# Axial attention on one core: q and k stored column by column within chunks of eight rows, own operands and v stores regrouped to match

### Which function is being tuned?

```python
q, k, v = (conv1x1(w, ln(x)).reshape(n, 16, 16, H, W) for w in (wq, wk, wv))   # n = 4 images, 16 heads of 16 channels
qk  = einsum('nhcij,nhciw->nhijw', q, k) / 16        # "own": a 128x128 matrix of scores for each image row i
qrq = einsum('nhcij,chjw->nhijw', q, rq) / 16        # "relative": for each column j, all rows i against a table
krk = einsum('nhcij,chjw->nhijw', k, rk) / 16
weight = softmax(qk + Gq * qrq + Gk * krk, axis=3)
out = einsum('nhijw,nhciw->nhcij', weight, Gv1 * v) + einsum('nhijw,chjw->nhcij', weight, Gv2 * rv)
x = x + conv1x1(wo, out)
# then layer norm, gate, top 8 tokens per expert, two-layer experts, scatter-add
```

### Which lines change?

Within a chunk of 8 rows, q and k now lie in DRAM as `8 * column + row` in place of `128 * row + column`. ScalarE writes that order when it copies a result of `project` out of PSUM. The relative operand of a partition is then read in 8 runs of 1 KB, where it was 64 runs of 128 B, and the moving operand of a relative matmul has 8 neighbouring elements in a row where each had stood 128 B apart. One DMA brings the q and k of a row group's 8 own rows, so a half unit takes 4 loads in place of 8; the own weights and the own moving operand are now read 32 B apart where they were contiguous. A row group owns 8 neighbouring rows of each 32, and with that each piece covers other rows (`row_of`, `piece`). A v store writes runs of four rows (2 KB) in place of one (512 B).

```diff
@@ project, ScalarE
-                    at = (j // 4) * BANK
-                    act.activation(qk_out[u][:, j % 4, at:at + BANK], qk_ps[:, j % 4], ACT.Copy).then_inc(qk_read, 1)
+                    at = (j // 4) * ROWS // 2
+                    act.activation(qk_out[u][:, j % 4, :].rearrange("o (w i) -> o i w", i=ROWS)[:, at:at + ROWS // 2, :],
+                                   qk_ps[:, j % 4].rearrange("o (i w) -> o i w", w=W), ACT.Copy).then_inc(qk_read, 1)
@@ attend
-        qk = [s.sb(f"qk{b}", [P, IU, JG]) for b in range(2)]
-        own = [s.sb(f"own{b}", [P, 2, HROWS // G, W]) for b in range(2)]
+        qk = [s.sb(f"qk{b}", [P, IU // ROWS, JG, ROWS]) for b in range(2)]
+        own = [s.sb(f"own{b}", [P, 2, W, ROWS]) for b in range(2)]
+        def row_of(p, r):
+            return HROWS * (p // (PIECES // 2)) + ROWS * (2 * (p % 2) + r // HR) + HR * (p % (PIECES // 2) // 2) + r % HR
+        def piece(tile, p):
+            first = row_of(p, 0) - row_of(p, 0) % (2 * ROWS)
+            at = HR * (p % (PIECES // 2) // 2)
+            if len(tile.shape) == 2:
+                return tile[:, first:first + 2 * ROWS].rearrange("w (x r) -> w x r", x=2)[:, :, at:at + HR]
+            return tile[:, first:first + 2 * ROWS, :].rearrange("w (x r) j -> w x r j", x=2)[:, :, at:at + HR, :]
@@ load_qk
-                    sp.dma_start(qk[k % 2][32 * g:32 * g + 32, :, :],
-                                 d["qk"][bass.ds(h * 32, 32), pixel:pixel + IU * W].rearrange("r (i w) -> r i w", w=W)[:, :, g * JG:(g + 1) * JG])...
+                    sp.dma_start(qk[k % 2][32 * g:32 * g + 32, :, :, :].rearrange("r b j i -> r b (j i)"),
+                                 d["qk"][bass.ds(h * 32, 32), pixel:pixel + IU * W].rearrange("r (b g x) -> r b g x", g=G, x=ROWS * JG)[:, :, g, :])...
@@ load_own
-                for t in range(2):
-                    for g in range(G):
-                        rows = d["qk"][bass.ds(h * 32 + t * HD, HD), pixel:pixel + HROWS * W].rearrange("r (a x) -> r a x", a=HROWS // 16)
-                        sp.dma_start(own[half][32 * g:32 * g + HD, t, :, :].rearrange("r (a i) w -> r a (i w)", i=4),
-                                     rows[:, :, 4 * g * W:(4 * g + 4) * W]).then_inc(own_loaded[half], 16)
+                for g in range(G):
+                    sp.dma_start(own[half][32 * g:32 * g + HD, :, :, :].rearrange("r t w i -> r t (w i)"),
+                                 d["qk"][bass.ds(h * 32, 32), pixel + g * CHUNK:pixel + (g + 1) * CHUNK].rearrange("(t r) x -> r t x", t=2)).then_inc(own_loaded[half], 16)
@@ store of att_v
-                    sp.dma_start(att_v_out[...].rearrange("c (x g) w -> c x g w", g=G)[:, :, g, :],
-                                 att_v[a][32 * g:32 * g + HD, :, :, :].rearrange("c b r w -> c (b r) w"))...
+                    sp.dma_start(att_v_out[...].rearrange("c (b g r) w -> c b g (r w)", b=2, g=G)[:, :, g, :],
+                                 att_v[a][32 * g:32 * g + HD, :, :, :].rearrange("c b r w -> c b (r w)"))...
@@ relative matmul, own matmul, v matmul
-                ... rs[32 * g:32 * g + 32, j, :], qk[v % 2][32 * g:32 * g + 32, :, j],
+                ... rs[32 * g:32 * g + 32, j, :], qk[v % 2][32 * g:32 * g + 32, :, j, :],
-                ... own[half][32 * g:32 * g + 32, 1, at, :], own[half][32 * g:32 * g + 32, 0, at, :],
+                ... own[half][32 * g:32 * g + 32, 1, :, at], own[half][32 * g:32 * g + 32, 0, :, at],
-                        i = 16 * b + 4 * r + g
+                        i = 16 * b + 4 * g + r
@@ sums and normalising take piece(tile, k) for tile[:, k * PR:(k + 1) * PR]; exponentials and additions take row_of for p * PR + r
```

More of the change, by code:

```diff
@@ L175 @@
 GROUPS = CHALF * ROWS
+G = 4
 class LayerNorm:
@@ L383 @@
 BUFS = 4
-G = 4
 JG = W // G
@@ L469, in load_qk @@
                 for g in range(G):
-                    sp.dma_start(qk[k % 2][32 * g:32 * g + 32, :, :],
-                                 d["qk"][bass.ds(h * 32, 32), pixel:pixel + IU * W].rearrange("r (i w) -> r i w", w=W)[:, :, g * JG:(g + 1) * JG]).then_inc(qk_loaded[k % 2], 16)
+                    sp.dma_start(qk[k % 2][32 * g:32 * g + 32, :, :, :].rearrange("r b j i -> r b (j i)"),
+                                 d["qk"][bass.ds(h * 32, 32), pixel:pixel + IU * W].rearrange("r (b g x) -> r b g x", g=G, x=ROWS * JG)[:, :, g, :]).then_inc(qk_loaded[k % 2], 16)
             def load_own(h, k, half):
                 pixel = (k // HU) * PIX + (k % HU) * IU * W + half * HROWS * W
-                for t in range(2):
-                    for g in range(G):
-                        rows = d["qk"][bass.ds(h * 32 + t * HD, HD), pixel:pixel + HROWS * W].rearrange("r (a x) -> r a x", a=HROWS // 16)
-                        sp.dma_start(own[half][32 * g:32 * g + HD, t, :, :].rearrange("r (a i) w -> r a (i w)", i=4),
-                                     rows[:, :, 4 * g * W:(4 * g + 4) * W]).then_inc(own_loaded[half], 16)
+                for g in range(G):
+                    sp.dma_start(own[half][32 * g:32 * g + HD, :, :, :].rearrange("r t w i -> r t (w i)"),
+                                 d["qk"][bass.ds(h * 32, 32), pixel + g * CHUNK:pixel + (g + 1) * CHUNK].rearrange("(t r) x -> r t x", t=2)).then_inc(own_loaded[half], 16)
             def load_v(h, k, a):
@@ L493, in store @@
                 for g in range(G):
-                    sp.dma_start(att_v_out[n, bass.ds(h * HD, HD), row + a * HROWS:row + (a + 1) * HROWS, :].rearrange("c (x g) w -> c x g w", g=G)[:, :, g, :],
-                                 att_v[a][32 * g:32 * g + HD, :, :, :].rearrange("c b r w -> c (b r) w")).then_inc(v_stored[a], 16)
+                    sp.dma_start(att_v_out[n, bass.ds(h * HD, HD), row + a * HROWS:row + (a + 1) * HROWS, :].rearrange("c (b g r) w -> c b g (r w)", b=2, g=G)[:, :, g, :],
+                                 att_v[a][32 * g:32 * g + HD, :, :, :].rearrange("c b r w -> c b (r w)")).then_inc(v_stored[a], 16)
                 sp.wait_ge(r_read, FILLS * u + 2 * a + 2)
@@ L589, in relative @@
                 g, j = 2 * (1 - t % 2) + gg, t // 2 * JB + jj
-                return pe.matmul(ps[:, 4 + gg, jj * IU:(jj + 1) * IU], rs[32 * g:32 * g + 32, j, :], qk[v % 2][32 * g:32 * g + 32, :, j],
+                return pe.matmul(ps[:, 4 + gg, jj * IU:(jj + 1) * IU], rs[32 * g:32 * g + 32, j, :], qk[v % 2][32 * g:32 * g + 32, :, j, :],
                                  start=True, stop=True, tile_position=(32 * g, 0))
@@ L595, in before_own @@
                 if p % (PIECES // 2) == 0:
-                    pe.wait_ge(own_loaded[half], 128 * u + 128)
+                    pe.wait_ge(own_loaded[half], 64 * u + 64)
                 later(pe, added, HALVES * u + 2 * p - 2)
@@ L600, in own_score @@
                 half, g, at = p // (PIECES // 2), 2 * (p % 2) + gg, p % (PIECES // 2) // 2 * 4 + r
-                return pe.matmul(ps[:, g, r * W:(r + 1) * W], own[half][32 * g:32 * g + 32, 1, at, :], own[half][32 * g:32 * g + 32, 0, at, :],
+                return pe.matmul(ps[:, g, r * W:(r + 1) * W], own[half][32 * g:32 * g + 32, 1, :, at], own[half][32 * g:32 * g + 32, 0, :, at],
                                  start=True, stop=True, tile_position=(32 * g, 0))
@@ L682, in exp_half @@
                 for r in range(HR):
-                    i = p * HR + r
+                    i = row_of(p // 2, p % 2 * HR + r)
                     last = act.activation(scores[v % BUFS][:, i, :], scores[v % BUFS][:, i, :], ACT.Exp, bias=negmax[v % BUFS][:, i:i + 1], scale=-1.0)
@@ L721, in sums_of @@
             def sums_of(u, v, k):
-                rows = slice(k * PR, (k + 1) * PR)
                 dve.wait_ge(exped, HALVES * u + 2 * k + 2)
-                dve.tensor_reduce(total[v][:, rows], scores[v][:, rows, :], AX_X, ALU.add).then_inc(summed, 1)
+                dve.tensor_reduce(piece(total[v], k), piece(scores[v], k), AX_X, ALU.add).then_inc(summed, 1)
                 dve.wait_ge(summed, PIECES * u + k + 1)
-                dve.reciprocal(inverse[v][:, rows], total[v][:, rows]).then_inc(inverted, 1)
+                dve.reciprocal(piece(inverse[v], k), piece(total[v], k)).then_inc(inverted, 1)
             def read_v(u, b):
@@ L739, in add_and_largest @@
                 for r in range(PR):
-                    i = p * PR + r
+                    i = row_of(p, r)
                     last = dve.tensor_tensor_reduce(out=scores[v][:, i, :], in0=ps[:, 2 * (p % 2) + r // HR, (r % HR) * W:(r % HR + 1) * W], in1=scores[v][:, i, :],
@@ L776, in normalise @@
             def normalise(u, v, p):
-                rows = slice(p * PR, (p + 1) * PR)
                 pool.wait_ge(inverted, PIECES * u + p + 1)
-                pool.tensor_tensor(scores[v][:, rows, :], scores[v][:, rows, :], inverse[v][:, rows].unsqueeze(2).broadcast_to([P, PR, W]),
+                pool.tensor_tensor(piece(scores[v], p), piece(scores[v], p), piece(inverse[v], p).unsqueeze(3).broadcast_to([P, 2, HR, W]),
```

### Where does the old version spend its time?

How to read it: one execution, slowest core, us unless ns; L and a number is a source line. 1 busy time by engine, 2 the same in 40 slices (tenths; PEclk the granted TensorE clock), 3 DMA queues, 4 the chain that set the end, 5 groups by cost and what they waited for, 6 DMA issues and landing times. The chain is left out here.

```text
span 7632.5 us, 283123 instructions
## 1 busy us (share of the span) xinstructions
PE 6427.4 (84%) x106442; PEld 4996.6 (65%) x106442; DVE 5360.4 (70%) x20905; ACT 4705.9 (62%) x11171; POOL 2477.5 (32%) x1267
## 2 busy tenths in 40 slices
PE   4999999788988898898898898898889776676548
PEld 3555555477877787787787787787778532232248
DVE  5445444357877777787787787787788798898820
ACT  0444444368888888887788788887888443343300
POOL 0000000024444444444444444444444332232110
PEclk6999999979999999999999999999999998898855
DMA  7555555545666666666666566566666676686422
GB/s 215 208 208 198 199 208 208 172 84 121 119 125 121 118 122 121 121 121 122 119 123 123 118 122 127 118 120 122 123 120 129 175 264 198 198 267 198 156 95 93
DMA packets 1869338, 1148.32 MB, mean 150 GB/s; under 512 B 1166305, under 2 KB 1627745, under 8 KB 1865889
## 3 DMA queue, kind: packets, MB, share of 16 engines
q1 hardware_dynamic: 1678560, 842.65, 48.8%
q10 hardware_dynamic: 188352, 285.27, 10.1%
q0 software_dynamic: 1024, 2.09, 0.1%
HBM read 708.04 MB, written 421.56 MB: 148 GB/s over the span
## 5 line engine op out<-in xcount | busy, mean ns | idle before, releaser
L779 POOL TENSOR_TENSOR att_scores<-att_scores,att_inverse 128x1024 f32<-128x1024 f32 x1024 | 1992.1, 1948 | 2121.6 <-DVE att_inverse L726 2121.6
L684 ACT ACTIVATE att_scores<-att_scores,att_negmax 128x128 f32<-128x128 f32 x8192 | 2514.9, 394 | 95.7 <-issue 89.8
L741 DVE CUSTOM_DVE_ANT_0 att_scores<-att_ps,att_scores 128x128 f32<-128x128 f32 x8192 | 1819.3, 289 | 960.8 <-PE att_ps L601 913.8
L590 PE MATMUL att_ps<-att_qk,att_rs 32*128 32x64 f32 x32768 | 2214.7, 297 | 50.6 <-DMA att_qk<-qk 40.2
L601 PE MATMUL att_ps<-att_own 32*128 32x128 f32 x16384 | 1817.5, 323 | 472.6 <-ACT att_scores L677 178.1
L601 PEld LDWEIGHTS att_ps<-att_own 32*128 32x128 f32 x16384 | 1616.3, 192 | 791.1 <-issue 460.2
L590 PEld LDWEIGHTS att_ps<-att_qk,att_rs 32*128 32x128 f32 x32768 | 2034.3, 197 | 52.5 <-issue 46.0
L643 PE MATMUL att_ps<-att_scores,att_rv 128*16 128x64 f32 x32768 | 1380.9, 332 | 7.3 <-ACT att_att_r L691 7.2
L677 ACT ACTIVATE att_scores<-att_ps 128x1024 f32<-128x1024 f32 x1024 | 1031.8, 1008 | 370.9 <-PE att_ps L590 370.7
L724 DVE TENSOR_REDUCE att_total<-att_scores 128x8 f32<-128x1024 f32 x1024 | 1241.7, 1213 | 0.0
L643 PEld LDWEIGHTS att_ps<-att_scores,att_rv 128*16 128x16 f32 x32768 | 1127.3, 120 | 24.3 <-issue 10.5
(11 more groups left out here) (147 smaller groups left out, 5082.7 us busy)
## 6 DMA issues: line engine op xcount, KB each, us to landing
qk<-proj_qk_out ACTq DMA_DIRECT2D x64, 2048.0 KB, 8.6
att_qk<-qk SPq DMA_DIRECT2D x512, 256.0 KB, 6.1
att_own<-qk SPq DMA_DIRECT2D x2048, 64.0 KB, 2.4
proj_x<-in_x_dram SPq DMA_DIRECT2D x128, 512.0 KB, 4.3
v_t<-proj_v_out ACTq DMA_DIRECT2D x64, 1024.0 KB, 11.3
att_vt<-v_t SPq DMA_DIRECT2D x256, 256.0 KB, 3.0
att_v<-att_att_v SPq DMA_DIRECT2D x1024, 64.0 KB, 2.4
att_r<-att_att_r SPq DMA_DIRECT2D x1024, 64.0 KB, 2.1
```

The lines of the kernel that those rows point to most:

```text
L590: return pe.matmul(ps[:, 4 + gg, jj * IU:(jj + 1) * IU], rs[32 * g:32 * g + 32, j, :], qk[v % 2][32 * g:32 * g + 32, :, j], start=True, st ...
L684: last = act.activation(scores[v % BUFS][:, i, :], scores[v % BUFS][:, i, :], ACT.Exp, bias=negmax[v % BUFS][:, i:i + 1], scale=-1.0)
L741: last = dve.tensor_tensor_reduce(out=scores[v][:, i, :], in0=ps[:, 2 * (p % 2) + r // HR, (r % HR) * W:(r % HR + 1) * W], in1=scores[v][: ...
L779: pool.tensor_tensor(scores[v][:, rows, :], scores[v][:, rows, :], inverse[v][:, rows].unsqueeze(2).broadcast_to([P, PR, W]), ALU.mult).th ...
```

### How long did it take before?

| What | Value |
|---|---|
| Time, median of 3 runs (lowest to highest) | 7639.1 us (7636.14 to 7643.5) |
| Profiled execution, its span | 7634.19 us, 7632.5 us |
| Busy: TensorE, weight loads, VectorE, ScalarE, GpSimd | 84%, 65%, 70%, 62%, 32% |
| Window 3000 to 4500 us (inside `attend`), busy of 1500 us | TensorE 1338.26, VectorE 1186.16, ScalarE 1240.11, GpSimd 713.34 |
| The same window: granted clock, DMA share | 0.95, 0.62 |
| DMA packets of the whole run, under 512 B | 1869338, 1166305 |
| `att_qk` loads | 512 of 256.0 KB, 6.1 us to landing |
| `att_own` loads | 2048 of 64.0 KB, 2.4 us to landing |
| `att_v` stores | 1024 of 64.0 KB, 2.4 us to landing |

### Faster or slower?

Change in run time: -0.34%.

| | Before | After |
|---|---|---|
| Time, median of 14 runs (lowest to highest) | 7646.77 us (7636.14 to 7659.82) | 7622.18 us (7593.68 to 7636.07) |
| Ratio, 95% interval | | 0.9966 [0.9956, 0.9977] |
| Span of the profiled execution | 7632.5 us | 7605.6 us |
| DMA packets of the whole run | 1869338 | 804335 |

The forecast was 7450 us, within 7330 to 7680.

A forecast was written before the change was run, and what follows sets the result against it. TensorE was taken to set the pace in the attention stage. Some 130 us of own-operand waits, 25 of store waits and 45 of clock made about 200 us saved, against 10 lost on strides: 7450 us, range 7330 to 7680.

The forecast's parts named there:

- the exchange of strides: Attention matmuls on TensorE: relative reads get neighbouring elements, own reads 32 B steps, mostly hidden; set at 10 us lost.
- the way to slower: Attention stage: strided own matmuls become the longest of each piece, time ends near 7850 us; chance of slower 0.19.
- The gain on the transfers: Attention stage: shorter waits for DMA and stores, with the lower clock behind each wait, save about 200 us.
- The wait for own operands: TensorE in the attention stage waits 173.5 us for the own operands' DMA; some 130 us should go.
- The wait for the r stores: Attention stage: copies of results wait 50.4 us for their stores; some 25 us should go.
- the clock: TensorE's granted clock is only 0.53 in the ten microseconds behind one wait; fewer waits save some 45 us more.
- The DMA share: Busy share of the DMA engines in the attention stage, expected to fall well below 0.62, and late own loads with it.
- The strided write of ScalarE in the projection: Projection stage: ScalarE's strided write has idle time to fall into; no size given.
- The neighbouring elements of the relative operand: Relative matmul on TensorE, 295 ns for 64 columns 128 B apart, gets neighbouring elements; no separate gain given.

### Why the forecast of 7450 us was wrong: a gain of 24.6 us where some 190 were forecast

**The main cause.** The change gains 143.5 us by its other parts, which is put down to its transfers, and loses about 111 us because TensorE now reads both own operands (the q and k of a row's own scores) in 32 B steps. With the own operands of the changed kernel read contiguously, and nothing else altered, the time was 7508.29 us, 0.9821 of before, where the change itself gave 0.9966. With the 32 B steps put alone into the kernel before, the time rose by 85 us to 7736.58 us, and its own matmul and weight load showed the same 440 and 329 ns as in the changed kernel.

**The step that failed: most of a longer own read was to stay hidden, and the exchange of strides was set at 10 us lost.** It measured 111 us in the changed kernel. The argument was that own row groups have half as many instructions as the relative ones, which run beside them. But each of those instructions is longer, 128 columns of moving operand against 64, and both its parts lengthened, the matmul from 321 to 440 ns and the weight load from 191 to 329. What could hide this was little. In a piece followed in the middle of the attention stage, the own matmuls ended 0.36 us ahead of the relative ones before, and 0.29 us behind them after, so the own ones now set the end. The piece's scores, from the first own matmul to the first matmul with v, took 2.23 in place of 1.98 us, and so did the median piece. As an estimate, 0.25 us x 1024 pieces is 256 us of TensorE; the 162 us by which its wait for ScalarE's copies fell (166.0 to 3.6 us) took part of that, and some 94 us were left, near the 111 us measured. The slack was there, but for less than two thirds of the cost. The 166.0 us stood in the profile before, beside the 173.5 us of waiting for own operands, and the forecast did not use them. That the time fell at all, and lies inside the forecast's 7330 to 7680 us, does not support the hidden exchange: it is what two larger amounts left of each other.

**The warning sign was in the profile.** That matmuls with widely spaced operands are dear was read from the trace (64 columns 512 B apart at 332 ns against 128 contiguous ones at 284). The forecast gave it as the way to slower: the own matmuls become the longest of each piece, and the time ends near 7850 us. That mechanism was the true one. Its price was too high there and too low in the sum: it ate the gain and no more. The Trainium skill, in "Advanced Engine Details and Errata", section "SBUF Cachelines", says that SBUF has lines of 16 bytes and that reading a different line with every access costs performance. This case's own matmul agrees: either operand alone at 32 B steps made it about 100 ns longer (318 to 414 or 418). The relative matmul hardly does: its elements 128 B apart made it 12 ns longer (281 to 293).

**The gain on the transfers was of the right kind, and sized too high.** About 200 us were forecast, 143.5 us measured with the own steps out of the way. The wait for own operands was to lose 130 of 173.5 us. It stood at 53.2 us in the changed kernel, but there the slower TensorE helped: with the own operands contiguous it stood at 92.0, so the transfers took off about 81 us. The wait for the r stores was to lose 25 of 50.4 us and lost all. A further 45 us were to come from the clock, and no run measured that term by itself. The nearest pair of traces points to less: with own operands contiguous and relative ones 128 B apart again, TensorE reads as it did before, and its busy time was 6406.7 us in place of 6427.4, at a mean granted clock of 0.915 in place of 0.905. That is some 21 us.

**The reason given for the gain was wrong in one part.** The DMA share was to fall well below 0.62. It stayed at 0.61, with less than half as many packets. With own operands contiguous it was 0.62, and with the own loads split into 64 KB again on top of that 0.54, so the halving of the own loads raised the share again, and without it the longer runs would seem to have lowered it. Yet with 0.54 the kernel was 32 us slower, so the share does not tell the price here. What moved is SyncE's queue, which issues everything in order. Before, it seldom waited for an own buffer to come free (135.8 us of 4180), which suggests that it was behind with issuing. In the run with contiguous own operands it waited 1245.3 us there. The instruction that issues a relative load lasts 1466 ns in the trace before and 371 ns after (means of 3000 to 4500 us), and there are half as many own loads. That the freed queue is the whole of the 143.5 us is argued from this; shown is that splitting the own loads cuts its spare time to 701.6 us and gives back 32 us. The rest, about 100 us, was not divided among the longer runs and the new row order.

**What held.** The strided write of ScalarE in the projection was to fall into idle time, and did: its copy went from 596 to 1103 ns, while TensorE's idle time ahead of the q and k matmuls went from 32.4 to 33.1 us. The neighbouring elements of the relative operand were given little, and gave nothing measurable: with those reads 128 B apart again the time was 7509.48 against 7508.29 us.

### What carries over to other kernels?

When a layout is changed for the DMA's sake, price the other readers of the same tile: here one operand set got longer runs and the other got strides, in the weights as well as in the moving operand, and the second took back about three quarters of the gain. Before a cost is called hidden, read the slack that is to hide it as numbers and set the longer duration against them: here the own matmuls of a piece ended 0.36 us ahead of the relative ones, and TensorE waited 166 us in all for ScalarE. A DMA queue that seldom waits for its consumers may itself be late, as this one seemed to be with 135.8 us of such waits; look at them before the share of the DMA engines.

### What did the runs show of the hardware?

Reading weights in 32 B steps costs time, and not only reading the moving operand so: with the moving operand contiguous the weight load still took 327 ns in place of 190, and by the medians it carried about two thirds of the loss (71 of 111 us). Yet 64 columns 128 B apart cost a relative matmul only 12 ns in the mean (293 against 281) and the kernel nothing.

ScalarE's copy of 512 elements a partition, reading contiguous PSUM and writing fp32 32 B apart, took 1103 ns against 596 ns written contiguously. The page's rows, before and after:

```profile
L335 ACT ACTIVATE proj_qk_out<-proj_qk_ps 128x512 f32<-128x512 f32 x512 | 305.1, 596 | 625.5 <-PE proj_qk_ps L366 616.4
```

```profile
L336 ACT ACTIVATE proj_qk_out<-proj_qk_ps 128x512 f32<-128x512 f32 x512 | 564.6, 1103 | 423.5 <-PE proj_qk_ps L368 423.5
```

A busier share of the DMA engines went with a faster kernel: 0.62 with own loads of 128 KB (7508.29 us), 0.54 with the same bytes in loads of 64 KB (7540.51 us), both in the window of 3000 to 4500 us. With the larger own loads the v stores, 64 KB in both runs, took 3.2 us to landing, with the smaller ones 2.3.
